# The first routing front moved into the steps of the second feed-forward stage, whose normalisation moves from VectorE to ScalarE

**Profiler page.** The page is one execution under the profiler, slowest core; times in us unless marked ns, Lnnn a source line. Parts: engine busy times, 40 slices in busy tenths (PEclk is TensorE's granted clock), DMA queues, the critical chain, the costliest instruction groups (busy, mean ns, idle before and its releaser), DMA issues. The chain is left out here.

```text
span 1390.0 us, 34803 instructions
## 1 busy us (share of the span) xinstructions
PE 1267.3 (91%) x10236; PEld 1076.8 (77%) x10236; DVE 967.7 (70%) x4100; ACT 765.6 (55%) x1805; POOL 765.6 (55%) x1010
## 2 busy tenths in 40 slices
PE   7899999998686689999869999999999877999998
PEld 5667777777645578888759999998988766888887
DVE  6688888878676346556448787888888764555554
ACT  2378888884382234444337767766676543444443
POOL 2288888883424445555325556566686534245443
PEclk9999999998797899999979999999999998999999
DMA  5199970000021111221112112122221012122221
GB/s 146 46 273 271 271 220 0 0 3 1 21 94 39 38 31 29 29 32 29 16 50 56 49 49 51 47 50 51 54 61 46 24 44 64 37 30 31 29 31 15
DMA packets 102887, 85.27 MB, mean 61 GB/s; under 512 B 10791, under 2 KB 90505, under 8 KB 102490
## 3 DMA queue, kind: packets, MB, share of 16 engines
q1 hardware_dynamic: 84084, 65.51, 17.1%
q0 software_dynamic: 17280, 16.17, 6.7%
q10 hardware_dynamic: 1382, 1.83, 0.5%
HBM read 20.92 MB, written 45.78 MB: 48 GB/s over the span
## 5 line engine op out<-in xcount | busy, mean ns | idle before, releaser
L1973 POOL TENSOR_TENSOR attn_z<-attn_top,attn_z 128x256 f32<-128x256 f32 x256 | 154.2, 613 | 35.2 <-DVE attn_top L1923 34.5
L1923 DVE CUSTOM_DVE_ANT_0 attn_z<-banks,rel_bias 128x128 f32<-128x128 f32 (+1 forms) x512 | 147.3, 354 | 23.2 <-PE banks L2056 18.0
L2492 POOL TENSOR_TENSOR ret_rotated<-ret_twins 128x512 f32<-128x512 f32 x64 | 82.1, 1282 | 133.1 <-DVE ret_twins L2402 132.9
L2006 ACT ACTIVATE attn_prob<-banks 128x384 f32<-128x384 f32 x256 | 111.6, 488 | 20.8 <-PE banks L2066 14.4
L997 DVE SCALAR_TENSOR_TENSOR moe_block_act<-banks,moe_block_weights,moe_block_gated 128x128 f32<-128x128 f32 x276 | 77.8, 345 | 64.4 <-ACT moe_block_gated L1052 40.3
L1542 DVE SCALAR_TENSOR_TENSOR moe_block_act<-banks,moe_block_weights,moe_block_gated 128x128 f32<-128x128 f32 x276 | 77.7, 344 | 63.0 <-ACT moe_block_gated L1636 37.4
L2555 ACT ACTIVATE ret_normed<-banks,ret_head_shift,ret_head_rstd 128x128 f32<-128x128 f32 x256 | 96.3, 457 | 45.8 <-DVE ret_head_shift L2426 45.4
L2066 PE MATMUL banks<-ident,attn_z 128*128 128x128 f32 x768 | 111.1, 280 | 0.7
L2066 PEld LDWEIGHTS banks<-ident,attn_z 128*128 128x128 f32 x768 | 82.2, 140 | 20.8 <-issue 14.2
L2587 PE MATMUL banks<-ret_x_hi,ret_hi 128*128 128x256 f32 x256 | 84.8, 331 | 1.9 <-ACT ret_gate L2548 1.0
L1026 POOL DMA_INDIRECT y_rows<-moe_block_y,moe_taken x37 | 58.7, 1585 | 45.7 <-ACT moe_block_y L1062 36.9
(11 more groups left out here) (359 smaller groups left out, 4094.7 us busy)
## 6 DMA issues: line engine op xcount, KB each, us to landing
slots<-moe_pad SPq DMA_DIRECT2D x12, 2560.0 KB, 22.9
ret_twins<-ret_twins SPq DMA_DIRECT2D x256, 64.0 KB
moe_stage<-in_moe_w SPq DMA_DIRECT2D x4, 576.0 KB, 6.0
bias_reversed<-scratch SPq DMA_DIRECT2D x1, 2048.0 KB, 9.8
y_rows<-moe_pad SPq DMA_DIRECT2D x1, 2048.0 KB, 9.3
back_of_seq<-y_rows SPq DMA_DIRECT2D x16, 128.0 KB, 2.3
out<-x_res SPq DMA_DIRECT2D x8, 256.0 KB
ret_stage<-in_ret_w SPq DMA_DIRECT2D x16, 96.0 KB, 2.1
```

The costliest lines, as they stand in the source:

```text
L1923: last = dve.tensor_tensor_reduce(out=z[:, s, cols], in0=ps_s[:, i, cols], in1=bias, scale=1.0, scalar=-3.0e38, op0=ALU.add, op1=ALU.max, ...
L1973: pool.tensor_tensor(z[:, s, P:WIDTH], top[:, s, 1:2].to_broadcast([P, WIDTH - P]), z[:, s, P:WIDTH], ALU.subtract).then_inc(shifted1, 1)
L2006: act.activation(prob[:, slot(k, i), :], ps_p[:, i % 2, 0:WIDTH], ACT.Exp, scale=-1.0).then_inc(prob_ready, 1)
L2492: pool.tensor_tensor(rotated[:, k % 2], twins[:, k % 2, 0], twins[:, k % 2, 1], ALU.add).then_inc(rotated_ready, 1)
```

**Old kernel.**

- median of 3 runs: 1390.44 us (1385.91 to 1391.91)
- the profiled execution: 1391.72 us, span 1390.0 us
- busy over the span: PE 91%, PEld 77%, DVE 70%, ACT 55%, POOL 55%
- mean granted TensorE clock: 0.959
- DMA: 85.27 MB, mean 61 GB/s

**Computes.**

```python
x = x + 0.5 * L0_ffn(layernorm(x))
x = x + L0_attn(layernorm(x))
x = x + 0.5 * L0_ffn(layernorm(x))        # the second feed-forward stage
x = x + 0.5 * L1_ffn(layernorm(x))        # its routing is what the change moves
x = x + L1_attn(layernorm(x))
x = x + 0.5 * L1_ffn(layernorm(x))

def _L1_ffn_ref(hidden_states, router_w, bias, ...):
    logits = x @ router_w.T
    scores = sigmoid(logits)
    ...                                   # top 2 groups of 4, then top 4 experts, weights tw
    combine = (one_hot(topk_idx, E) * tw[..., None]).sum(1)
    routed = einsum('etd,te->td', y, combine)
    sh = silu(x @ sh_gate_w) * (x @ sh_up_w) @ sh_down_w
    return (routed + sh)
```

**Patch.** The routing's front becomes a class `RouteHead` whose pieces run in the steps of the second feed-forward stage: the statistics of group n in step n, behind the residual that they read, its normalised rows in step n+1, transposes and split in n+2, router and logits in n+3; three steps (8 to 10) are added at the end for what is left. It uses PSUM banks 6 and 7. The router product now has the tokens as its stationary operand, 12 small matmuls per group, so the logits come out with tokens on partitions; the copy and the transposes that turned them before are gone. The second stage's normalised x is no longer written by VectorE as (x - mean) * rstd; VectorE computes a shift (-mean * rstd) per token and ScalarE writes scale * x + shift. The split of the expert weights moves from steps 3 to 6 to steps -1 to 2. Buffers of attention (scores, probabilities, bias) and the results of the front (rows, split x, logits) share one arena of SBUF. The load of retention's weights moves from the start of `moe_route` to the start of `moe_blocks`, and GpSimd's part of that split runs two blocks later.

```diff
         def beside(engine, which):
 
-            return [(1, in_last_iteration(engine, GROUPS // U, split[2], split[which]))] if split else []
+            return [(1, in_first_iteration(engine, GROUPS // U, split[2], split[which]))] if split else []
+            def shift_of(it, u):
+                p = u % 2
+                dve.wait_ge(rstd_done, count(it, u))
+                dve.scalar_tensor_tensor(shift[:, p, :], mv[:, p, :, 0], -1.0, rstd[:, p, :], ALU.mult, ALU.mult).then_inc(shift_done, 1)
+
+            return Steps(dve, GROUPS // U, U, [(3, shift_of if scaled else normalise), (2, router_shift), (4, layernorm), (2, gates), (0, residual)])
 
         def gpsimd(pool):
             def inverse_std(it, u):
@@ -326,6 +332,15 @@
                 wait_free(act, y_ready, count(it, u, 4))
                 act.copy(xnT[:, u % 4, :], ps_t[:, u % 2, :]).then_inc(xnT_ready, 1)
 
+            def normalise(it, u):
+                p = u % 2
+                xg = x_group(it, u)
+                act.wait_ge(shift_done, count(it, u))
+                wait_free(act, xn_transposed, count(it, u, 2))
+                for j in range(GROUP):
+                    last = act.activation(xn[:, p, j, :], xg[:, j, :], ACT.Identity, bias=shift[:, p, j:j + 1], scale=rstd[:, p, j:j + 1])
+                last.then_inc(xn_ready, 1)
+
             def exponent(it, u):
                 act.wait_ge(shifted_ready, count(it, u))
                 act.activation(expd[:, u % 2], shifted[:, u % 2], ACT.Exp).then_inc(exp_ready, 1)
@@ -335,7 +350,7 @@
                 wait_free(act, y_ready, count(it, u, 2))
                 act.copy(omT[:, u % 2, :], ps_o).then_inc(omT_ready, 1)
 
-            return Steps(act, GROUPS // U, U, [(2, exponent), (3, copy_xT), (1, copy_omT)] + beside(act, 0)
+            return Steps(act, GROUPS // U, U, ([(3, normalise)] if scaled else []) + [(2, exponent), (3, copy_xT), (1, copy_omT)] + beside(act, 0)
                          + in_step(lambda n: opening.copy_flipped(act, n), 0, FFN_FLIPS))
 
+class RouteHead:
+
+    def __init__(self, nc, ctx, tag, used, banks, x_res, ident, neg_half, w, route, after_attention, after_ffn, router_ready):
         def sb(name, shape, dt=F32):
...
+        ps_t, ps_logit = banks[:, 6, :], banks[:, 7, 0:GROUP * MOE_E]
+
+        stats_done, aggr_done, eps_added, rstd_done = sem("stats_done"), sem("aggr_done"), sem("eps_added"), sem("rstd_done")
+        shift_done, xn_ready, xn_transposed = sem("shift_done"), sem("xn_ready"), sem("xn_transposed")
+        x_hi_ready, x_split, routed, logits_ready = sem("x_hi_ready"), sem("x_split"), sem("routed"), sem("logits_ready")
+
+        def wait_free(engine, semaphore, value):
+            if value > 0:
+                engine.wait_ge(semaphore, value)
+
+        def vector(dve):
+            def shift_of(g, _):
+                at = slice(g * GROUP, (g + 1) * GROUP)
+                dve.wait_ge(rstd_done, g + 1)
+                dve.scalar_tensor_tensor(shift[:, at], mv[:, at, 0], -1.0, rstd[:, at], ALU.mult, ALU.mult).then_inc(shift_done, 1)
+
+            def layernorm(g, _):
+                dve.wait_ge(after_ffn, g + 1)
+                dve.nop(nofuse=True)
+                for j in range(g * GROUP, (g + 1) * GROUP):
+                    last = dve.bn_stats(stats[:, j, :], x_res[:, j, :])
+                last.then_inc(stats_done, 1)
+                dve.wait_ge(stats_done, g + 1)
+                dve.nop(nofuse=True)
+                for j in range(g * GROUP, (g + 1) * GROUP):
+                    last = dve.bn_aggr(mv[:, j, :], stats[:, j, :])
+                last.then_inc(aggr_done, 1)
+
+            def split_x(g, _):
+                dve.wait_ge(x_hi_ready, g + 1)
+                dve.tensor_tensor(x_lo[:, g, :], ps_t, x_hi[:, g, :].bitcast(F32), ALU.subtract).then_inc(x_split, 1)
+
+            return Steps(dve, GROUPS, 1, [(-1, shift_of), (0, layernorm), (-2, split_x)])
+
+        def gpsimd(pool):
+            def set_tokens(g, _):
+                if g == 0:
+                    pool.wait_ge(after_attention, BATCHES)
+                    pool.iota(rows[:, :, ROW_TOKEN:ROW_TOKEN + 1].bitcast(I32), [[P, TILES], [0, 1]], base=0, channel_multiplier=1)
+                    pool.memset(rows[:, :, ROW_TOKEN + 1:], 0.0)
+
+            def inverse_std(g, _):
+                at = slice(g * GROUP, (g + 1) * GROUP)
+                pool.wait_ge(aggr_done, g + 1)
+                pool.nop(nofuse=True)
+                pool.tensor_scalar(var_eps[:, at], mv[:, at, 1], LN_EPS, None, ALU.add).then_inc(eps_added, 1)
+                pool.wait_ge(eps_added, g + 1)
+                pool.tensor_tensor(rstd[:, at], var_eps[:, at], neg_half[:, 0:GROUP], ALU.pow).then_inc(rstd_done, 1)
+
+            return Steps(pool, GROUPS, 1, [(0, set_tokens), (0, inverse_std)])
+
+        def scalar(act):
+            def copy_x_hi(g, _):
+                act.wait_ge(xn_transposed, g + 1)
+                act.copy(x_hi[:, g, :], ps_t).then_inc(x_hi_ready, 1)
+
+            def normalise(g, _):
+                act.wait_ge(shift_done, g + 1)
+                for j in range(g * GROUP, (g + 1) * GROUP):
+                    last = act.activation(rows[:, j, 0:C], x_res[:, j, :], ACT.Identity, bias=shift[:, j:j + 1], scale=rstd[:, j:j + 1])
+                last.then_inc(xn_ready, 1)
+
+            def copy_logits(g, _):
+                act.wait_ge(routed, g + 1)
+                act.copy(logits[:, g * GROUP:(g + 1) * GROUP, :].rearrange("p j e -> p (j e)"), ps_logit).then_inc(logits_ready, 1)
+
+            return Steps(act, GROUPS, 1, [(-2, copy_x_hi), (-1, normalise), (-3, copy_logits)])
+
+        def tensor(pe):
+            def transpose_x(g, _):
+                pe.wait_ge(xn_ready, g + 1)
+                wait_free(pe, x_split, g)
+                for j in range(GROUP):
+                    last = pe.transpose(ps_t[:, j * P:(j + 1) * P], rows[:, g * GROUP + j, 0:C], ident[:, :])
+                last.then_inc(xn_transposed, 1)
+
+            def router(g, _):
+                r_hi, r_lo = w["router"]
+                if g == 0:
+                    pe.wait_ge(router_ready, 1)
+                pe.wait_ge(x_split, g + 1)
+                wait_free(pe, logits_ready, g)
+                for j in range(GROUP):
+                    hi, lo = (part[:, g, j * P:(j + 1) * P] for part in (x_hi, x_lo))
+                    out = ps_logit[:, j * MOE_E:(j + 1) * MOE_E]
+                    pe.matmul(out, hi, r_hi, start=True, stop=False)
+                    pe.matmul(out, hi, r_lo, start=False, stop=False)
+                    last = pe.matmul(out, lo, r_hi, start=False, stop=True)
+                last.then_inc(routed, 1)
+
+            return Steps(pe, GROUPS, 1, [(-2, transpose_x), (-3, router)])
+
+        self.vector, self.gpsimd, self.tensor, self.scalar = vector, gpsimd, tensor, scalar
+
+
+class Routed:
+
+    def __init__(self, nc, arena, offset):
+        arena.take([P, 2, GROUPS, GT])
+        self.x_hi = nc.alloc_sbuf_tensor_at("routed_x_hi", [P, GROUPS, GT], F32R, offset=offset)
+        self.x_lo = nc.alloc_sbuf_tensor_at("routed_x_lo", [P, GROUPS, GT], F32R, offset=offset + 4 * GROUPS * GT)
+        self.rows, self.logits = arena.take([P, TILES, ROW]), arena.take([P, TILES, MOE_E])
+
+
+def moe_route(nc, tag, banks, used, x_res, ident, w, slots, places, route):
+
+    I32 = mybir.dt.int32
+    with ExitStack() as ctx:
+        def sb(name, shape, dt=F32):
+            return ctx.enter_context(nc.sbuf_tensor(f"{tag}_{name}", shape, dt))
+
+        bank = bank_taker(banks)
+
+        def sem(name):
+            return new_sem(nc, used, f"{tag}_{name}")
+
+        SG = SEG * MOE_G
+        rows, x_hi, x_lo, logits = route.rows, route.x_hi, route.x_lo, route.logits
         exp_l = sb("exp_l", [P, SEG, MOE_E])
         score = sb("score", [P, SEG, MOE_E])
         biased = sb("biased", [P, SEG, MOE_E])
...
-        @block.sync
-        def _(sync):
-            background(sync)
-
...
 
-            layernorm(0)
-            for g in range(GROUPS):
-                if g + 1 < GROUPS:
-                    layernorm(g + 1)
-                shift_of(g)
-                if g >= 2:
-                    split_x(g - 2)
-            split_x(GROUPS - 2)
-            split_x(GROUPS - 1)
             done = 0
             for s in range(SEGS):
                 for i in range(0, TOPK, 3):
...
             def sigmoid(s):
-                act.wait_ge(logits_transposed, (s + 1) * SEG // GROUP)
                 wait_free(act, topk_step, (s - 1) * 24 + 2)
-                act.activation(exp_l[:, :, :], ps_logit(s), ACT.Exp, scale=-1.0).then_inc(score_ready, 1)
+                act.activation(exp_l[:, :, :], logits[:, s * SEG:(s + 1) * SEG, :], ACT.Exp, scale=-1.0).then_inc(score_ready, 1)
 
             def silu(t):
                 act.wait_ge(hu_ready, t + 1)
...
 
-            normalise(0)
-            for g in range(GROUPS):
-                if g + 1 < GROUPS:
```

(117 more changed lines are left out.)

78 lines of the change are left out of this document (23 added, 55 removed).

**Forecast.** PE's 47 us was taken to bound the merged stretch; with some 5 us of drain, 52 instead of 62.7 us, a gain of 10 to 11 us, less 1 to 2 us for the late load: net 9 us, 1381.5 us, range 1373 to 1391.

**After the run.** Slower: a run takes 0.92% more time than it did.

The changed kernel takes 1401.40 us, median of 10 runs (1397.55 to 1403.61), against 1388.01 us for the kernel before (10 runs, 1384.53 to 1392.99): ratio 1.0092, 95% interval 1.0075 to 1.0110. It is slower by about 13 us, where a gain of 9 us was forecast. The profiled execution has a span of 1401.7 us against 1390.0 us.

What follows compares the result with a forecast made beforehand.

Steps and rivals of the forecast that it cites:

- The merged stretch as long as its busiest engine, plus 5 us: From 340 us to the top-k's first exponential: PE's 47 us plus some 5 us drain and block boundary, 52 us.
- The second stage before, bound by TensorE: Second feed-forward stage, 340 to 374 us: PE bounds it, busy 29.66 of 34 us at a granted clock of 0.78.
- TensorE's work: Merged stretch: PE has 29.66 + 21.54 = 51.2 us, less about 4 us of shared expert: 47 us.
- ScalarE takes over the normalised x, since it has room: Second feed-forward stage: ACT, 12.38 us of work in 34, takes 8 x 1.65 us more; merged about 41 us, below PE.
- The old front's time saved: Routing's front, last residual to first exponential, 26.8 us, laid over the stage: 52 instead of 62.7 us, gain 10 to 11.
- The late load of retention's weights, 1 to 2 us: Start of the expert blocks: the load, some 4 MB, now starts beside the first gathers and costs 1 to 2 us.
- The strongest way to the other side: Merged steps: PE at lower clock, each step waiting through ACT, PE, DVE for 7 us and more; 1393 us; slower 0.13.

**Why the prediction was wrong.**

The change was forecast to save 9 us, and it cost 13 us (ratio 1.0092, interval 1.0075 to 1.0110). The main cause is where two small pieces of work stand in the engines' in-order queues: a wait at the front of VectorE's step, and the normalised x behind other work of ScalarE. Each step of VectorE began with the shift of the routing's head, which waits for an inverse deviation from GpSimd, and GpSimd had 2.6 us of weight split ahead of it. VectorE stood idle for 4.7, 4.2 and 2.9 us in the first three steps, everything behind it in its queue stood too, and the eight residuals spread over 55.4 us instead of 34.9. With that shift moved to the end of VectorE's step the kernel took 1395.91 us (ratio 1.0050), 0.42 of the 0.92 points; with the stage's normalised x also back on VectorE it took 1390.47 us (ratio 1.0011), another 0.39 points. Together these two edits of order and place take away 0.81 points, give or take 0.3 (an estimate from the two intervals); that 0.42 is more than 0.39 isn't shown. They bring back the time of the kernel before, and not the gain that was forecast: with both, the first three steps are still 8.1 to 8.2 us, and VectorE is busy for 33.63 of the 36 us from 340 to 376 us.

Point by point:

- **The merged stretch as long as its busiest engine, plus 5 us.** This step failed, and it decided the sign. The sum took TensorE's busy 47 us, added 5 us of drain and boundary, and came to 52 us from 340 us to the first exponential of the top-k. It took 74.6 us. Over the stretch up to 376 us no engine was full: TensorE was busy for 25.5 of 36 us. The length came from a loop through queues: residual, statistics on VectorE, inverse deviation on GpSimd, shift at the front of VectorE's next step, residual. With no weight split in the step it measured 7.0 us, with one 9.4 to 10.5 us, where the first three old steps were 4.6 to 5.6 us. A sum of busy times has no term for that. GpSimd, whose 2.6 us splits set the length, is not in the sum at all.
- **The second stage before, bound by TensorE.** This reading, from 29.66 busy us of 34, does not hold. With the normalised x on ScalarE and nothing else changed, the same matmuls were done in 27.5 us from the first residual to the eighth, where the kernel before took 34.9 us. Some of TensorE's busy time was its lower clock: from 360 to 376 us it was granted 0.62 in the kernel before and 1.00 in this one.
- **TensorE's work.** Missized too. Its busy time from 340 to 415 us was 62.2 us, not 47 us. The 12 small router matmuls a group start 0.11 us apart at full clock and 0.21 us at the lower level, 1.3 or 2.5 us a group, and the granted clock was 0.67, 0.50, 0.73 and 0.55 in four windows on end, where 0.78 to 0.84 had been read off the kernel before. TensorE bound the stretch from 376 us on (26.89 of 27 us). With 4 router matmuls a group instead of 12, the two correction products left out, the kernel took 1396.51 us (ratio 1.0063), and the first three steps were 9.7, 9.7 and 10.5 us against 10.1, 9.7 and 10.5. So this is a cost of about 4 us (0.29 points, with intervals that overlap) in the later half, not the main one.
- **ScalarE takes over the normalised x, since it has room.** It had room on average (12.38 us of work in 34), but not at the moment that counts. The first group's normalise stood behind the last exponentials of attention in ScalarE's queue and started at 324.7 us instead of 315.6, and the first residual came 5.6 us later. Put alone into the kernel before, this part makes it no slower (1386.33 us, ratio 0.9980, interval 0.9962 to 0.9998): its steps get shorter, 27.5 us for the eight residuals instead of 34.9, and win the delay back. In the merged steps, bound by a wait, it costs 0.31 points (1396.86 us, ratio 1.0061, with the normalise alone back on VectorE).
- **The old front's time saved.** Right in kind: behind the last residual 27.5 us became 13.4 us. But the head as rewritten is longer than the old front. With all its steps behind the stage, it took 35.9 us, at a granted clock of 0.63 and then 0.50, against 27.5 us, and that kernel took 1408.90 us (ratio 1.0125). Merging the two saved 1.2 us of 70.0 us in the traces, within what executions differ by. The drain was 13.4 us where 5 us had been put, as three more steps are strung through VectorE, GpSimd, ScalarE and TensorE with nothing beside them.
- **The late load of retention's weights, 1 to 2 us.** This held. The pause of TensorE ahead of the first block's transpose went from 4.28 to 5.92 us. It was 5.8 to 6.0 us in the seven other kernels that have the late load and 4.30 us in the one other that has not; no run moved the load alone.
- **The strongest way to the other side** named the right kind of cause, steps that wait through the engines in turn at the lower clock, but left GpSimd out of the chain and put the step at 7 us; the time that it gave, 1393 us, was 8 us short.

What holds VectorE even when the wait is gone is the split itself. When GpSimd's inverse deviation was put ahead of the split, the wait fell to 1.5 us, but the shift, 0.16 us elsewhere, took 2.58 us and ended with the split of 2.62 us; the steps were still 9.4 us and the kernel took 1397.93 us (ratio 1.0068). The Trainium skill, page "SBUF — State Buffer", section "Who interferes with whom", says that a VectorE instruction with two SBUF inputs contends with a GpSimd instruction that reads SBUF, and calls the port pair that the two engines share an exclusive lock. The shift has both inputs in SBUF, and the trace agrees: the split began at 357.83 us and lasted 2.62 us, the shift began 0.06 us behind it and lasted 2.58 us. With the split moved back to the last steps, the 3 us a step moved with it (three steps of 7.0 us came first, then 10.2 and 9.4 us), and that kernel's ratio was 1.0055.

Two things stay open. What lowers the clock was not isolated: in the changed kernel it was 1.00 from 347 to 349 us, TensorE then waited 5.55 us for ScalarE's normalised x, and from 354 to 376 us it was 0.50, the lower level; in the kernel with both edits it was full from 360 to 376 us. But no run changed the clock alone. And why the kernel with both edits, whose exponential comes 5.4 us earlier than before in the one traced execution, has the same median as before: the trace shows 1.1 us lost from there to the first block, and 1.4 us behind it; the rest lies within the spread between executions.

**What to carry to other kernels.**

Before work is merged into the steps of a pipeline, follow one step round its loop: for each engine's in-order queue, ask which wait stands first, on which engine its producer runs, and what stands ahead of the producer there. Here a 0.16 us instruction at the front of the step left its engine idle for 3 to 5 us in each of three steps, and moving it to the end of the same step gave back 0.42 points, some 5.8 us. And an engine that has room by its share may have none where it is wanted: a handed-over instruction starts behind what already stands in that queue.

**What the runs showed of the hardware.**

A VectorE instruction that works on 4 elements a partition can last as long as the GpSimd instruction that it meets. Which ones are held is seen in one stretch of the changed kernel's DVE timeline, while GpSimd's split ran from 340.80 to 343.42 us:

```profile
341.05 0.19 DVE L245 TENSOR_TENSOR ffn_logit<-banks,lora_router_b 128x32 f32<-128x32 f32 x1 [1.03 <-PE banks L304]
341.16 0.18 DVE L246 COPY ffn_mid<-banks 128x32 f32<-128x32 f32 x1
341.28 0.19 DVE L248 TENSOR_REDUCE ffn_top<-ffn_logit 128x4 f32<-128x32 f32 x1
341.50 1.97 DVE L250 TENSOR_TENSOR ffn_shifted<-ffn_logit,ffn_top 128x32 f32<-128x32 f32 x1
```

The first two read PSUM, with at most one input in SBUF, and the third has one input: they ran at their usual 0.2 us. The fourth has two inputs in SBUF and was held to 343.47 us. In the kernel before, the same split met a `TENSOR_SCALAR` with one SBUF tensor of 128x128, and four of those took 3.44 us at 355.61 us instead of 1.11 us.
